# Where the matmul engine reads the number of a tile's expert in a 16-expert stage

## The chip, the cores and the metric

The kernel runs on one core of a Trainium2 chip. The metric is the device time of one launch in microseconds. A core has a matmul engine (TensorE, PE in the profile; its weight loads have a row of their own, PEld), a vector engine (DVE), a scalar engine (ACT), a general engine (POOL) and a sync engine (SP) that issues transfers. Each has its own list of instructions, which its sequencer takes in order. The engines meet through semaphores only.

## The reference, cut to what matters

The program is four layers of attention and feed-forward on 1024 tokens of 256 numbers. The change lies in the feed-forward of the third layer, a mixture of 16 experts of which each token takes four:

```
logits = x2 @ gate_w.T
probs = softmax(logits)
top_w, top_i = top_k(probs, 4);  top_w = top_w / sum(top_w)
gu = einsum('th,eih->tei', x2, w1);  g, u = gu[..., :176], gu[..., 176:]
act = silu(g) * u
down = einsum('tei,ehi->teh', act, w2)
routed = einsum('te,teh->th', wfull, down)
shared = (silu(sg) * su) @ sh_down_w.T
return hid + routed + shared
```

Here `wfull` holds the four weights of a token at its experts' places. The reference runs all experts on all tokens. The kernel runs an expert only on the tokens that chose it.

## The kernel before, in words

Earlier steps write each token's row into a table in memory, sorted by expert. The stage `moe_16` cuts this table into TILES = 47 tiles of up to 128 tokens, each with one expert. Which expert a tile has is known only at run time: the vector engine writes it into `expert_i`, one number for each tile.

All engines walk over the same 63 units in the same order. Units 0 to 9 are halves of the shared expert, units 10 to 56 are the 47 tiles, and units 57 to 62 are the rest of the shared expert. The order of the instructions is written out by hand in each engine's list. In round m the matmul engine does this:

- `up(m)`: the gate product, two matmuls of 352 columns into `psG`. For a tile it waits until the tokens are in `xgT` (semaphore `xgT_ready`), loads the tile's expert number from `expert_i` into a register (line 3737, `value_load`), and uses the register in the address of the weights (line 3745).
- `turn_tokens`: transposes the next tile's tokens (`xg`, brought in by a transfer) into `psX`, line 3752. The vector engine then copies them to `xgT` (line 3637) and raises `xgT_ready`.
- `turn_act(m-1)`: transposes the activations of the unit before (lines 3758 and 3759). The vector engine copies these too (line 3642).
- `down(m-2)`: the down product of the unit two before, two matmuls of 256 columns (lines 3784 and 3785). It uses the expert register of that tile once more.

The scalar engine takes silu of the gate half (line 3700), the vector engine multiplies it with the other half (line 3631), the scalar engine copies the down product out (line 3710) and stores it (line 3705). The sync engine loads the tiles (line 3578), with four buffers.

Of the kernel before, what the change touches and what calls it, by code (L numbers as in the profile page):

```python
# [32 lines left out]
def wait(eng, sem, value):  # L33

    if isinstance(value, (int, np.integer)) and value <= 0:
        return
    eng.wait_ge(sem, value)
# [3136 lines left out]
E2 = 16  # L3174
# [326 lines left out]
TILES = TOP2 * NT // P + E2 - 1  # L3501
# [3 lines left out]
def moe_16(nc, G, A, routes, W2, R):  # L3505

    with ExitStack() as ctx:
# [20 lines left out]
        expert_i, row_i = T.sb("expert_i", [P, 1], I32), T.sb("row_i", [P, 1], I32)  # L3529
# [15 lines left out]
        xg_turned, xgT_ready, up_ready, silu_ready, act_ready, turned, actT_ready = (  # L3545
            T.sem("xg_turned"), T.sem("xgT_ready"), T.sem("up_ready"), T.sem("silu_ready"), T.sem("act_ready"),
            T.sem("turned"), T.sem("actT_ready"))
# [7 lines left out]
        with nc.Block() as block:  # L3555
            @block.sync
            def _(sp):
                shared = A["L2f_shT"].rearrange("p (s j i) -> p j s i", s=2, i=I2)
                for c in range(KC):
                    sp.dma_start(shw[:, c, :].rearrange("p (s i) -> p s i", s=2), shared[c * P:(c + 1) * P, 1, :, :])\  # L3560
                        .then_inc(shared_loaded, 16)
                halves = A["L2f_sdT"].rearrange("(j i) d -> i j d", j=2)
                sp.dma_start(shd[:, :, :], halves[0:P, :, :]).then_inc(shared_down_loaded, 16)
                sp.wait_ge(tails_zeroed, 1)
                sp.dma_start(sht[0:TAIL, :, :], halves[P:I2, :, :]).then_inc(shared_down_loaded, 16)

                rows_of = A["L2f_w2T"].rearrange("e i d -> i e d")
                sp.dma_start(w2[:, :, :], rows_of[0:P, :, :]).then_inc(w_loaded, 16)
                sp.wait_ge(tails_zeroed, 2)
                sp.dma_start(w2t[0:TAIL, :, :], rows_of[P:I2, :, :]).then_inc(w_loaded, 16)  # L3570

                sp.dma_start(R.wq[:, :, :], A["L3_xattn_Wq"].rearrange("(c p) o -> p c o", p=P)).then_inc(R.wq_loaded, 16)

                def load_tokens(i):
                    s = i % NB
                    wait(sp, xg_turned, i - NB + 1)
                    at = sp.value_load(row_i[i:i + 1, 0:1], min_val=0, max_val=ROWS - P)
                    sp.dma_start(xg[s][:, :], G.rows[bass.ds(at, P), :]).then_inc(x_loaded[s], 16)

                sp.wait_ge(listed, 2)  # L3580
                sp.wait_ge(routes.scattered, 16 * B * TOP2)
                for i in range(TILES):
                    load_tokens(i)
# [138 lines left out]
            @block.tensor  # L3722
            def _(pe):
                pe.wait_ge(W2.shared_loaded, 16 * KC)

                experts = {}

                def up(m):
                    wait(pe, act_ready, m - 2)
                    i, n = tile_at(m), half_at(m)  # L3730
                    if i is not None:
                        pe.wait_ge(xgT_ready, i + 1)
                        if i == 0:
                            pe.wait_ge(listed, 2)
                            pe.wait_ge(W2.w1_loaded, 16 * KC)
                            pe.wait_ge(w_loaded, 16 * 2)
                        experts[i] = pe.value_load(expert_i[i:i + 1, 0:1], min_val=0, max_val=E2 - 1)
                    if m == 1:
                        pe.wait_ge(shared_loaded, 16 * KC)
                    for c in range(KC):  # L3740
                        if i is None:
                            x, w = G.ctxT[:, c, n // 2, :], (W2.shared, shw)[n % 2][:, c, :]
                        else:
                            x, w = xgT[i % 2][:, c, :], w1[:, c, bass.ds(experts[i], 1), :].rearrange("p a i -> p (a i)")
                        last = nc.tensor.matmul(psG[m % 3][:, 0:2 * I2], x, w, start=(c == 0), stop=(c == KC - 1))  # L3745
                    last.then_inc(up_ready, 1)

                def turn_tokens(i):
                    pe.wait_ge(x_loaded[i % NB], 16 * (i // NB + 1))
                    wait(pe, xgT_ready, i)  # L3750
                    for c in range(KC):
                        last = nc.tensor.transpose(psXT[:, c, :], xg[i % NB][:, c * P:(c + 1) * P], G.ident[:, :])  # L3752
                    last.then_inc(xg_turned, 1)

                def turn_act(m):
                    pe.wait_ge(act_ready, m + 1)
                    wait(pe, actT_ready, m - 1)
                    nc.tensor.transpose(psT[m % 2][:, 0, :], act_row[m % 2][:, 0:P], G.ident[:, :])
                    nc.tensor.transpose(psT[m % 2][:, 1, :], act_row[m % 2][:, P:2 * P], G.ident[:, :]).then_inc(turned, 1)

                def down(m):
                    pe.wait_ge(actT_ready, m + 1)
                    if m == 0:
                        pe.wait_ge(shared_down_loaded, 16 * 2)
                    i, n, r = tile_at(m), half_at(m), result_at(m)
                    begins, ends = i is not None or n % 2 == 0, i is not None or n % 2 == 1
                    if begins and r == 1:
                        pe.wait_ge(routes.count_taken, B - 1)
                    if begins and r >= 2:
                        last = r - 2  # L3770
                        if last < AHEAD // 2:
                            pe.wait_ge(shared_added, last + 1)
                        elif last < AHEAD // 2 + TILES:
                            pe.wait_ge(yg_ready, last - AHEAD // 2 + 1)
                        else:
                            pe.wait_ge(shared_added, last - TILES + 1)
                    y = psY[r % 2][:, 0:D]
                    if i is None:
                        head, tail = shd[:, n % 2, :], sht[:, n % 2, :]
                    else:  # L3780
                        e = experts.pop(i)
                        head = w2[:, bass.ds(e, 1), :].rearrange("p a d -> p (a d)")
                        tail = w2t[:, bass.ds(e, 1), :].rearrange("p a d -> p (a d)")
                    nc.tensor.matmul(y, actT[m % 2][:, 0, :], head, start=begins, stop=False)
                    nc.tensor.matmul(y, actT[m % 2][:, 1, :], tail, start=False, stop=ends).then_inc(down_done, 1)

                for m in range(UNITS + 2):
                    if m < UNITS:
                        up(m)
                    if AHEAD <= m < AHEAD + TILES - 1:  # L3790
                        turn_tokens(m + 1 - AHEAD)
                    if 0 < m <= UNITS:
                        turn_act(m - 1)
                    if m > 1:
                        down(m - 2)
                    if m == 0:
                        routes.turn(pe, G, B - 1)
                    if m == 1:
                        routes.count(pe, G, B - 2, psY[1][:, 0:E2])
                        routes.logits(pe, G, B - 1)  # L3800
                    if m == 4:
                        routes.count(pe, G, B - 1)
                    if m == AHEAD - 1:
                        turn_tokens(0)
# [177 lines left out]
```

## Time and profile before

| | |
|---|---|
| median of 3 runs | 1829.64 us (1829.42 to 1832.25) |
| profiled execution, own time | 1832.25 us |
| its span in the trace | 1830.5 us |
| PE busy | 1539.7 us, 84% of the span |
| DVE, ACT, POOL busy | 72%, 45%, 35% |
| line 3745 on tiles, PE | 188 passes, 67.9 us, 14.5 us idle before them |

Times in the trace are counted from the span's start. A busy share is an average over the whole program. The stage `moe_16` takes some 200 us of it, from about 1365 to 1563 us. PE's busy time counts a pass until its modelled end, and passes overlap, so idle time of PE is shorter than the time in which it could have begun another pass. How far apart passes start says more. A row "idle before <- issue" is time for which the profile shows no semaphore that PE waited for.

### The profile page before, as it was taken

What the parts mean: (1) busy time and instruction counts of PE and PEld (TensorE: products, weight loads), DVE (VectorE), ACT (ScalarE), POOL (GpSimd) and SP (SyncE); (2) the same over time, 40 slices, a digit from 0 to 9 for tenths busy, and PEclk for the clock granted to TensorE, in tenths of its full rate; (3) what the DMA queues carried; (4) which work ended last, traced back from release to release, by engine and by line L of the source; (5) the groups of instructions that cost most, each with busy time, mean ns of one, the idle gap of its engine ahead of it and who ended that gap; (6) DMA issues with size and microseconds to landing.
All of it is one profiled execution on the core that took longest, in us unless ns stands there. A gap on an engine that the chain in (4) does not pass through costs nothing. (4 is left out here: it accounts for less than half of the span.)

```text
span 1830.5 us, 29179 instructions
## 1 busy us (share of the span) xinstructions
PE 1539.7 (84%) x9134; PEld 1127.3 (62%) x9134; DVE 1326.5 (72%) x3728; ACT 822.1 (45%) x2363; POOL 641.3 (35%) x750
## 2 busy tenths in 40 slices
PE   4798899897456889888897799999978999799994
PEld 3443344464135677666775687888866666688883
DVE  6799878688986998898988347576455333478887
ACT  3133455475454776766776132333331222245552
POOL 1400011476646788877875210111121000421000
PEclk9899999699578999999999899999998999899997
DMA  4255400200949300000000600000045222522110
GB/s 161 59 144 168 154 1 1 86 1 2 160 88 345 115 1 1 1 2 1 1 1 1 203 17 17 13 24 12 13 165 164 87 87 67 206 99 98 70 45 12
DMA packets 103592, 132.50 MB, mean 72 GB/s; under 512 B 14160, under 2 KB 89136, under 8 KB 99472
## 3 DMA queue, kind: packets, MB, share of 16 engines
q1 hardware_dynamic: 87680, 106.23, 18.5%
q0 software_dynamic: 8992, 18.23, 4.1%
q10 hardware_dynamic: 6768, 6.16, 1.0%
q8 instruction: 77, 1.26, 0.3%
q14 instruction: 75, 0.61, 0.1%
HBM read 85.75 MB, written 46.94 MB: 72 GB/s over the span
## 5 line engine op out<-in xcount | busy, mean ns | idle before, releaser
L2458 PE MATMUL l2fa_psQ<-l2fa_xT,l2f_home 128*128 128x128 f32 x1024 | 123.8, 281 | 6.5 <-DMA l2f_home<-in_L2f_kvT 6.5
L2458 PEld LDWEIGHTS l2fa_psQ<-l2fa_xT,l2f_home 128*128 128x128 f32 x1024 | 120.6, 197 | 8.8 <-DMA l2f_home<-in_L2f_kvT 6.9
L653 POOL TENSOR_TENSOR l0f_diag<-g_identb,l0f_mask 128x1024 bf16<-128x1024 bf16 x16 | 32.0, 2030 | 208.5 <-PE l0f_psA L948 194.9
L2964 ACT ACTIVATE l2x_probs<-l2x_psS,l2x_nmax 128x128 f32<-128x128 f32 x256 | 90.9, 375 | 13.7 <-DVE l2x_nmax L2883 13.7
L3247 POOL TENSOR_TENSOR route_rrms<-route_vrms,g_minus_half 128x1 f32<-128x1 f32 x8 | 5.6, 706 | 253.5 <-DVE route_vrms L3269 253.5
L2795 POOL TENSOR_TENSOR l2x_vsm<-l2x_vraw,l2x_smooth_row 128x512 f32<-128x512 f32 x64 | 91.8, 1434 | 0.0
L3822 POOL DMA_INDIRECT routed_rows<-rows,route_slot_of x32 | 31.9, 996 | 170.6 <-DMA rows<-moe_yg 158.8
L2786 POOL TENSOR_TENSOR l2x_probs<-l2x_probs,l2x_rtotal 128x512 f32<-128x512 f32 x64 | 66.6, 1041 | 70.8 <-DVE l2x_rtotal L2889 70.8
L3637 DVE COPY moe_xgT<-moe_psX 128x256 f32<-128x256 f32 x47 | 20.0, 425 | 93.3 <-PE moe_psX L3752 93.3
L3106 PEld LDWEIGHTS l2x_psS<-l2x_kT,l2x_qT 128*128 128x128 f32 x512 | 66.4, 193 | 23.7 <-issue 22.4
L3745 PE MATMUL moe_psG<-l2f_home,moe_xgT 128*128 x188 | 67.9, 484 | 14.5 <-issue 14.5
L1591 ACT ACTIVATE l2fa_probs<-l2fa_psS,l2fa_bias 128x128 f32<-128x128 f32 x128 | 45.3, 366 | 76.7 <-DVE l2fa_bias L1575 76.7
L775 ACT COPY l0f_held<-l0f_psA 128x512 f32<-128x512 f32 x64 | 37.5, 586 | 88.6 <-PE l0f_psA L834 47.8
L1050 POOL TENSOR_TENSOR l1a_probs<-l1a_probs,l1a_rtotal 128x512 f32<-128x512 f32 x64 | 65.3, 1042 | 28.8 <-DVE l1a_rtotal L1088 28.7
L3057 PE MATMUL l2x_psN<-g_ident,l2x_qn 128*128 128x128 f32 x256 | 41.6, 285 | 39.3 <-ACT l2x_qn L2973 22.7
L1134 ACT ACTIVATE l1a_probs<-l1a_psS,l1a_nmax 128x256 f32<-128x256 f32 x128 | 59.0, 473 | 32.4 <-PE l1a_psT L1162 28.8
L931 PE MATMUL l0f_psH<-l0f_wT,l0f_xm 128*128 128x512 bf16 x256 | 67.1, 385 | 5.9 <-DVE l0f_h L748 4.8
L3106 PE MATMUL l2x_psS<-l2x_kT,l2x_qT 128*128 128x128 f32 x512 | 69.6, 279 | 2.1 <-ACT l2x_probs L2964 2.1
L3007 ACT COPY l2x_pT<-l2x_psT 128x512 f32<-128x512 f32 x64 | 37.6, 587 | 73.5 <-PE l2x_psT L3114 73.5
L2458 PE MATMUL l3a_psQ<-l3a_xT,routed_wq 128*128 128x128 f32 x512 | 66.7, 286 | 2.9 <-ACT l3a_qT L2417 2.3
L3122 PE MATMUL l2x_psO<-l2x_pT,l2x_vsm 128*128 128x128 f32 x512 | 67.9, 276 | 1.1 <-issue 1.1
L2768 POOL TENSOR_TENSOR l2x_qrstd<-l2x_qve,g_minus_half 128x4 f32<-128x4 f32 x64 | 66.7, 1041 | 5.3
(543 smaller groups left out, 4637.5 us busy)
## 6 DMA issues: line engine op xcount, KB each, us to landing
rows<-g_row SPq DMA_DIRECT2D x1, 18304.0 KB, 59.9
kT_ctx<-l0f_held SPq DMA_DIRECT2D x32, 256.0 KB, 3.6
v_ctx<-l0f_held SPq DMA_DIRECT2D x32, 256.0 KB, 3.7
l3a_kT<-kT_ctx SPq DMA_DIRECT2D x8, 1024.0 KB, 4.8
l3a_v<-v_ctx SPq DMA_DIRECT2D x8, 1024.0 KB, 5.3
l0f_wrow<-in_L_ffn_w SPq DMA_DIRECT2D x24, 256.0 KB, 3.0
moe_xg<-rows SPq DMA_DIRECT2D x47, 128.0 KB, 2.1
rows<-moe_yg ACTq DMA_DIRECT2D x47, 128.0 KB, 1.7
```

The costliest lines, as they stand in the source:

```text
L931: last = nc.tensor.matmul(psH[:, k, :], xm[b % 2][:, k, c, e, :], wT[:, 2 * e:2 * e + 2, c, :], start=(e == 0 and c == 0), stop=(e == E0 - ...
L1050: nc.gpsimd.tensor_tensor(probs[:, u, j, :, :], probs[:, u, j, :, :], rtotal[:, u, j, :].unsqueeze(2).to_broadcast([P, 2, D]), ALU.mult)\
L1134: last = nc.scalar.activation(probs[:, u, j, m, :], psS[2 * u + j][:, m, :], ACT.Exp, bias=nmax[:, u, j, m:m + 1], scale=1.0, accum_out=to ...
L1591: last = nc.scalar.activation(self.probs[s][:, j, :], self.psS[:, j, :], ACT.Exp, bias=self.bias[:, s, j:j + 1], scale=self.scale, accum_o ...
L2458: last = nc.tensor.matmul(psQ[bank][:, j, :], w[:, c, h * HD:(h + 1) * HD], xT[u][:, c, :], start=(c == 0), stop=(c == KC - 1))
L2768: ins = nc.gpsimd.tensor_tensor(qrstd[:, t % 2, :], qve[:, :], G.minus_half[:, 0:4], ALU.pow)
L2786: nc.gpsimd.tensor_tensor(probs[:, n % 2, :, :], probs[:, n % 2, :, :], rtotal[:, n % 2, :].unsqueeze(2).to_broadcast([P, 4, P]), ALU.mult)\
L2795: nc.gpsimd.tensor_tensor(vsm[:, j % 3, 4 * g:4 * g + 4, :].rearrange("p (g r) d -> p g r d", r=2), vraw[:, j % 2, 2 * g:2 * g + 2, :].uns ...
L2964: last = nc.scalar.activation(probs[:, n % 2, j, :], psS[:, j, :], ACT.Exp, bias=nmax[:, n % 2, j:j + 1], scale=1.0, accum_out=total[:, n ...
L3106: last = nc.tensor.matmul(psS[:, j, :], qT[:, n % 4, j, :], kT[:, n // 2 % 2, 2 * (n % 2) + j // 2, :], start=True, stop=True)
L3122: last = nc.tensor.matmul(psO[:, j, :], vsm[:, n // 2 % 3, 4 * (n % 2) + j, :], pT[:, n % 2, j, :], start=True, stop=True)
L3745: last = nc.tensor.matmul(psG[m % 3][:, 0:2 * I2], x, w, start=(c == 0), stop=(c == KC - 1))
```

## The change

The load of the expert number is moved on the matmul engine. Tile 0's number is loaded before the wait for its tokens. Each later tile's number is loaded right behind the gate product of the tile before, ahead of the transposes of the next tokens. The number of loads (47) and everything else stay as they are.

```diff
+                def load_expert(i):
+                    experts[i] = pe.value_load(expert_i[i:i + 1, 0:1], min_val=0, max_val=E2 - 1)
+
                 def up(m):
                     wait(pe, act_ready, m - 2)
                     i, n = tile_at(m), half_at(m)
                     if i is not None:
-                        pe.wait_ge(xgT_ready, i + 1)
                         if i == 0:
                             pe.wait_ge(listed, 2)
                             pe.wait_ge(W2.w1_loaded, 16 * KC)
                             pe.wait_ge(w_loaded, 16 * 2)
-                        experts[i] = pe.value_load(expert_i[i:i + 1, 0:1], min_val=0, max_val=E2 - 1)
+                            load_expert(0)
+                        pe.wait_ge(xgT_ready, i + 1)
...
                     last.then_inc(up_ready, 1)
+                    if i is not None and i + 1 < TILES:
+                        load_expert(i + 1)
```

On PE, one round in the middle of the tiles, before. The listing names a semaphore by its first holder: `l2fa_row_done` is `xgT_ready`, `l2fa_loaded0` is `act_ready`, `l2fa_loaded2` is `actT_ready`, `l2fa_kv_loaded0` is `yg_ready`, and `l2fa_count_taken` is the arrival of the tile's tokens.

```order
L3752 MATMUL moe_psX<-g_ident,moe_xg 128x128 [waits l2fa_row_done,l2fa_count_taken]
L3752 MATMUL moe_psX<-g_ident,moe_xg 128x128
L3758 MATMUL moe_psT<-g_ident,moe_act_row 128x128 [waits l2fa_loaded2,l2fa_loaded0]
L3759 MATMUL moe_psT<-g_ident,moe_act_row 128x128
L3784 ISA [waits l2fa_kv_loaded0,l2fa_loaded2]
L3784 MATMUL moe_psY<-moe_w,moe_actT 128x256
L3785 REGISTER_ALU
L3785 MATMUL moe_psY<-moe_w2t,moe_actT 128x256
L3737 TENSOR_LOAD moe_expert_i [waits l2fa_row_done,l2fa_loaded0]
L3737 ISA x2
L3745 ISA
L3745 MATMUL moe_psG<-l2f_home,moe_xgT 128x352
```

The load and its two ISA steps stand between the wait for the tokens and the gate product. The same round on PE after the change, where the lines have other numbers (3745 is 3748, 3752 is 3757, 3758 is 3763, 3784 is 3789, and the load is 3729):

```order
L3748 MATMUL moe_psG<-l2f_home,moe_xgT 128x352
L3729 TENSOR_LOAD moe_expert_i
L3729 ISA x2
L3757 MATMUL moe_psX<-g_ident,moe_xg 128x128 [waits l2fa_row_done,l2fa_count_taken]
L3757 MATMUL moe_psX<-g_ident,moe_xg 128x128
L3763 MATMUL moe_psT<-g_ident,moe_act_row 128x128 [waits l2fa_loaded2,l2fa_loaded0]
L3764 MATMUL moe_psT<-g_ident,moe_act_row 128x128
L3789 ISA [waits l2fa_kv_loaded0,l2fa_loaded2]
L3789 MATMUL moe_psY<-moe_w,moe_actT 128x256
L3790 REGISTER_ALU
L3790 MATMUL moe_psY<-moe_w2t,moe_actT 128x256
L3748 ISA [waits l2fa_row_done,l2fa_loaded0]
```

The load has no wait left and stands ahead of the transposes of the next tokens; behind the wait for the tokens only the address of the weights is left. On PE at the first tile, before (the other names are the list of tiles and the loads of the weights):

```order
L3752 MATMUL moe_psX<-g_ident,moe_xg 128x128 [waits l2fa_down_loaded]
L3752 MATMUL moe_psX<-g_ident,moe_xg 128x128
L3737 TENSOR_LOAD moe_expert_i [waits l0f_kv_stored0,l2fa_ones_made,l2fa_numbered,l2fa_row_done,l2fa_loaded0]
L3737 ISA x2
L3745 ISA
```

And after the change:

```order
L3757 MATMUL moe_psX<-g_ident,moe_xg 128x128 [waits l2fa_down_loaded]
L3757 MATMUL moe_psX<-g_ident,moe_xg 128x128
L3729 TENSOR_LOAD moe_expert_i [waits l0f_kv_stored0,l2fa_numbered,l2fa_ones_made,l2fa_loaded0]
L3729 ISA x2
L3748 ISA [waits l2fa_row_done]
```

The wait for the tokens (`l2fa_row_done`) has moved from ahead of the load to behind it.

## Rows read from the trace of the kernel before

**Rows 1.** Windows: busy time, PE's granted clock, DMA share of three stretches.

```profile
core 0: us, PE busy (x) PEld busy (x) DVE busy (x) ACT busy (x) POOL busy (x), PEclk, DMA share, GB/s
1402.00:1543.00 141.00, 127.84 (x558) 85.03 (x559) 46.63 (x139) 31.01 (x90) 0.00 (x0) 1.00 0.27 81
1558.00:1573.00 15.00, 6.77 (x29) 5.58 (x28) 7.44 (x20) 0.59 (x1) 9.51 (x11) 0.67 0.54 186
1098.00:1236.00 138.00, 133.52 (x928) 115.18 (x927) 93.59 (x239) 46.45 (x161) 17.63 (x20) 1.00 0.05 18
```

**Rows 2.** Waits, 1402.3 to 1541.7: total us, times, longest us.

```profile
DVE moe_xgT L3637 <- PE moe_psX L3752: 93.3, 46, 2.8
...
PE moe_psG L3745 <- issue: 14.5, 47, 1.6
```

**Rows 3.** Timeline, one round, 1470.2 to 1473.4: start, duration, engine, line, [idle before].

```profile
1470.27 0.38 PE L3752 MATMUL moe_psX<-g_ident,moe_xg 128*128 128x128 f32 x2
...
1470.49 0.27 PE L3758 MATMUL moe_psT<-g_ident,moe_act_row 128*128 128x128 f32 x1
...
1470.69 0.43 DVE L3637 COPY moe_xgT<-moe_psX 128x256 f32<-128x256 f32 x1 [2.03 <-PE moe_psX L3752]
...
1470.93 0.41 PEld L3785 LDWEIGHTS moe_psY<-moe_w2t,moe_actT 128*128 128x128 f32 x2
...
1471.14 0.59 PE L3785 MATMUL moe_psY<-moe_w2t,moe_actT 128*128 x2
...
1472.01 0.89 PEld L3745 LDWEIGHTS moe_psG<-l2f_home,moe_xgT 128*128 128x128 f32 x4 [0.68 <-issue]
1472.02 1.45 PE L3745 MATMUL moe_psG<-l2f_home,moe_xgT 128*128 x4 [0.28 <-issue]
1473.01 0.14 PEld L3752 LDWEIGHTS moe_psX<-g_ident,moe_xg 128*128 128x128 f32 x1
1473.30 0.27 PE L3752 MATMUL moe_psX<-g_ident,moe_xg 128*128 128x128 f32 x1
```

**Rows 4.** Line 3737, 1402.5 to 1545: ns min/median/max, first and last start.

```profile
L3737 PEldq TENSOR_LOAD <-moe_expert_i x46: 298/306/317, 1404.5 to 1540.8; - x46
L3737 PEldq FUSED_REGOPS  x46: 151/151/156, 1404.9 to 1541.2; - x46
L3737 PEldq SEQ_ASSERT  x46: 18/18/18, 1405.1 to 1541.4; - x46
```

**Rows 5.** PE's sequencer by line, in the round of rows 3.

```profile
L3732 PEldq EVENT_SEMAPHORE  x1: 51/51/51, 1471.2 to 1471.2; - x1
...
L3737 PEldq TENSOR_LOAD <-moe_expert_i x1: 310/310/310, 1471.3 to 1471.3; - x1
...
L3745 PEldq FUSED_REGOPS  x2: 46/46/46, 1471.9 to 1472.0; - x2
...
L3784 PEldq FUSED_REGOPS  x1: 46/46/46, 1472.5 to 1472.5; - x1
```

**Rows 6.** Timeline of PE around the last tile, 1541 to 1553.

```profile
1541.58 1.45 PE L3745 MATMUL moe_psG<-l2f_home,moe_xgT 128*128 x4 [0.28 <-issue]
...
1543.51 0.59 PE L3785 MATMUL moe_psY<-moe_w2t,moe_actT 128*128 x2
1543.94 1.35 PE L3745 MATMUL moe_psG<-l2f_home,g_ctxT 128*128 128x352 f32 x4
...
1546.21 1.35 PE L3745 MATMUL moe_psG<-moe_shw,g_ctxT 128*128 128x352 f32 x4
```

**Rows 7.** Timeline of PE around the first tile, 1395.5 to 1402.5.

```profile
1400.25 0.38 PE L3752 MATMUL moe_psX<-g_ident,moe_xg 128*128 128x128 f32 x2
1402.26 0.56 PE L3745 MATMUL moe_psG<-l2f_home,moe_xgT 128*128 x1 [1.63 <-issue]
```

**Rows 8.** Line 3737 at the first tile, 1401 to 1403.

```profile
L3737 PEldq TENSOR_LOAD <-moe_expert_i x1: 483/483/483, 1401.3 to 1401.3; - x1
```

**Rows 9.** DMA issues: count, KB each, median us from issue to landing.

```profile
moe_xg<-rows SPq DMA_DIRECT2D x47, 128.0 KB, 2.1
```

## The prediction

> **What bounds the kernel now.** The change touches 47 value loads on the matmul engine (PE) in one stage, so I read the windows first. From 1402 to 1543 us PE has passes under way for 127.84 of 141 us, the vector engine is busy for 46.63 and the scalar engine for 31.01, and the granted clock is 1.00, which is 2.4 GHz [rows 1]. The reader is to see that only PE can be the bound by work there, and that it isn't quite full. The waits say the rest: the vector engine waits 93.3 us for the transposed tokens, so it is ahead, and PE stands idle 14.5 us ahead of the gate product for no semaphore that the view names [rows 2].
>
> The timeline of one round shows what that idle time is [rows 3]. A round takes 1473.30 - 1470.27 = 3.03 us. Over all tiles the same comes out: the first tile's gate product starts at 1402.26 [rows 7], the last one's at 1541.58 [rows 6], and 139.32 / 46 = 3.03. Inside a round, the tokens' transposes start at 1470.27, their copy by the vector engine ends at 1470.69 + 0.43 = 1471.12, and the next gate product's weights start only at 1472.01, 0.89 us after that copy. In these 0.89 us stand the wait, which lets go at 1471.2, the load at 1471.3, and the first address for the gate product at 1471.9 [rows 5]. So the round is a closed loop: transposes, copy, wait, load, gate product, next transposes. PE's sequencer holds the load inside it, because it stands behind the wait.
>
> How short can a round be? The rounds of the shared expert behind the tiles have no load and no token transposes, and PE runs them without a gap: 1546.21 - 1543.94 = 2.27 us, with the gate product 0.43 us behind the start of the down product's last two passes [rows 6]. The two token transposes add 1470.49 - 1470.27 = 0.22 [rows 3]. PE's own work is thus 2.49 us a round, and 0.54 of the 3.03 is lost.
>
> **The old place.** The three operations of a load last 306 + 151 + 18 ns, together 0.48 us [rows 4]; with the pauses between them it is some 0.6 to 0.7 us from 1471.3 to 1471.9 [rows 5]. I take 0.65. Without it the gate product's weights could start at 1472.01 - 0.65 = 1471.36. The last weights of the down product end at 1470.93 + 0.41 = 1471.34, and a gate product without a gap would begin its passes at 1471.14 + 0.43 = 1471.57 [rows 3, 6]. Weights that start at 1471.36 take 0.19 and are in just then. So the wait for the tokens, which is what is late next, is met almost exactly. The loop itself would then take 2.38 us: 1.09 from the transposes to 1471.36, and 1473.30 - 1472.01 = 1.29 from there to the next transposes. That is 0.11 less than PE's 2.49, and PE's own work becomes the bound. The old place gives 139.32 - 46 x 2.49 = 24.8 us.
>
> **The new place.** 46 loads now stand between a gate product and the next token transposes. They wait for no semaphore, but they are in the sequencer's order, and behind each are queued those transposes, `turn_act`, `down` and the next wait. No row shows a load with matmuls still to be issued ahead of it, so its cost there has to be bounded. From below it is nothing, if the sequencer does it while PE works off the gate product. A gain is excluded, since the same 46 loads are done. From above all of it shows: 0.65 us plus the 0.41 worked out under the rivals.
>
> The rows speak for the lower end. In the round shown, the sequencer worked out an address for the down product at 1472.5 [rows 5]. PE then still had most of the gate product, which lasts to the transposes at 1473.30, and the four transposes ahead of it [rows 3]. So PE takes matmuls into a queue and its sequencer runs ahead. And the load of that round began at 1471.3, while the down product's passes lasted to 1471.14 + 0.59 = 1471.73: it doesn't wait until PE is done.
>
> The Trainium skill puts it likewise in "Perfetto Trace Analysis", section "Sequencer Loop": engine instructions are pushed into a queue, control instructions run in the sequencer. The same page, section "Per-engine timelines", also has the side that speaks against the change: a sequencer-only instruction must end before the next is fetched, so all that stands behind the load is late by it. By the first alone the new place costs nothing, by the second it costs what sticks out of the queue; no row here shows a load behind a filled queue.
>
> How much would stick out? The wait lets go at 1471.16 at the earliest, 0.04 behind the copy. First and second address follow as before (1471.9 and 1472.0, with the next operation some 0.1 behind), so the load starts near 1471.5 and ends near 1472.15, and the transposes are handed over by 1472.3. PE wants them when? The gate product would run from 1471.57 for 2.27 - 0.43 - 0.66 = 1.18 us (0.66 is 1471.14 - 1470.49, from the activations' transposes to the last two down passes) to 1472.75, and the transposes' weights start 1473.30 - 1473.01 = 0.29 earlier, at 1472.46 [rows 3, 6]. There is some 0.15 us to spare. I take nothing.
>
> **The first tile and the rest.** Tile 0's load took 483 ns [rows 8], and PE stood idle 1.63 us there [rows 7]. It now runs while the tokens are still on their way, and with its two smaller operations (0.17) and pauses (0.18) 0.8 us goes. Behind the last tile the next unit follows its gate product after 1543.94 - 1541.58 = 2.36 instead of 2.27, as the first weights there weren't covered [rows 6]; that is 0.1 more. The other engines have room in 2.49 us: the vector engine works 46.63 / 46 = 1.0 us a round, the scalar engine 0.7 [rows 1]. A tile's transfer takes 2.1 us to land [rows 9]; with four buffers it can start once the tile four before is transposed, nearly four rounds or 10 us ahead. The gathers behind the stage wait for its last store, so all that follows starts earlier by the same amount.
>
> **The sum.** 24.8 + 0.8 + 0.1 = 25.7 us. Against the profiled execution's own time (1832.25, span 1830.5) that gives 1806.5. That execution is the slowest of the three, 2.6 us above the median, and against the median of 1829.64 it gives 1804 us, which I forecast. Its own range is 1801 to 1808. Up, because the weights may come up to 0.1 us late in each of 46 rounds (4.6 us). Either way, because PE's clock is at 0.67 of full speed on the mean from 1558 to 1573, where PE has little work [rows 1]: half of its 6.77 busy us there, some 3 us, hang on when it falls and rises.
>
> **Rivals.**
> First, *the token loop binds* rather than PE: the load's end or the copy comes 0.1 to 0.2 us late. For it speaks that both slacks (0.11 and 0.15) are small. A round of 2.6 gives 139.32 - 119.6 = 19.7, plus 0.8: 1809 us.
>
> Second, *the load can start only when the last gate pass is on PE*, that is, with nothing left to issue. In the old place that was always so: the down product's last weights end at 1471.34 and the load starts at 1471.3 [rows 3, 5]. The transposes' weights would then start 0.1 + 0.65 + 0.15 = 0.90 us after the last gate weights instead of 0.29, uncovered (0.1) where they are covered now (0.29): their passes come at 1.00 instead of 0.59, and a round takes 2.49 + 0.41 = 2.90. The gain is 46 x 0.13 + 0.8 = 6.8: 1823 us. Against it speaks the address at 1472.5 with a full queue, though that is another operation.
>
> Third, *slower*: the load waits until the gate product has ended. The last gate pass ends 1.45 - 0.70 = 0.75 after its weights start (1472.02 + 1.45, and 1472.01 + 0.89 - 0.19). The load then begins 0.65 later than under the second rival, and a round takes 3.55: 46 x 0.52 = 24 us more, less 0.8, which is 1853 us. This sits in the loop, since the transposes behind the load are its first link. It decides from where the load starts 0.23 us behind the last gate weights, for then the delay eats the 0.54. Against it speaks that the load ran beside the down product's passes.
>
> That the fuller stretch costs PE its clock is a fourth, small one: from 1098 to 1236 PE had passes under way for 133.52 of 138 us at 1.00 [rows 1].
>
> **Chances.** Forecast 0.78; token loop 0.09; load behind the last issue 0.06; slower 0.05; clock or something that I don't see 0.02. From 1801 to 1811 the first two are covered. What a measurement of this kernel tells from no change is 0.2%, or 3.7 us: the first three cases are all faster by more than that, so 0.93 faster, 0.02 the same, 0.05 slower.
>
> **What would show it.** After the change a round in the middle of the tiles should take 2.49 us from token transposes to token transposes, with no idle time ahead of the gate product or the transposes; tiles 0 to 46 should take some 114.5 us. The load should start while gate passes are still to come. If the idle time has moved ahead of the transposes (line 3757), the second or the third rival holds, told apart by the round's length, 2.90 or 3.55. If it stays ahead of the gate product, the loop binds. I'm wrong if the stretch shrinks by 25 us and the whole program doesn't: then a later stage took it back.

## The result and the profile after

| | before | after |
|---|---|---|
| median | 1829.73 us (4 runs) | 1804.18 us (4 runs, 1798.09 to 1809.5) |
| profiled execution, own time | 1832.25 us | 1809.5 us |
| its span | 1830.5 us | 1807.7 us |

The ratio is 0.9849 with a 95% interval of 0.982 to 0.9878, so 22 to 33 us faster. Forecast were 1804 us, in a range of 1801 to 1811.

The windows come first again. The stretch is that from the first tile's gate product to the last one's, in the kernel after (columns as in rows 1):

```profile
1400.30:1514.70 114.40, 114.40 (x552) 87.96 (x553) 46.51 (x139) 30.59 (x89) 0.00 (x0) 1.00 0.33 100
```

PE has passes under way in all of the 114.40 us, where it had 127.84 of 141 before [rows 1]. The vector and the scalar engine do the same work as before in less time. The waits in that stretch, of the kernel after:

```profile
DVE moe_xgT L3637 <- PE moe_psX L3757: 68.0, 46, 1.8
...
PEld moe_psX L3757 <- issue: 7.1, 46, 0.2
PE moe_psG L3748 <- DVE moe_xgT L3637: 0.7, 1, 0.7
```

The 14.5 us that PE stood idle ahead of the gate product [rows 2] are gone. Only the first tile's wait for its tokens is left, 0.7 us where 1.63 stood [rows 7], and it now has the token copy as its releaser. The vector engine still waits for the transposes, 68.0 us instead of 93.3, as its round has become shorter. The 7.1 us of the weights are 0.15 us a round between the two weight loads of the transposes, where PE's passes run on.

One round in the timeline of the kernel after, to be laid beside rows 3:

```profile
1471.18 0.38 PE L3757 MATMUL moe_psX<-g_ident,moe_xg 128*128 128x128 f32 x2
...
1471.60 0.42 DVE L3637 COPY moe_xgT<-moe_psX 128x256 f32<-128x256 f32 x1 [1.48 <-PE moe_psX L3757]
...
1472.05 0.59 PE L3790 MATMUL moe_psY<-moe_w2t,moe_actT 128*128 x2
...
1472.27 1.00 PEld L3748 LDWEIGHTS moe_psG<-l2f_home,moe_xgT 128*128 128x128 f32 x4
...
1472.48 1.35 PE L3748 MATMUL moe_psG<-l2f_home,moe_xgT 128*128 x4
...
1473.37 0.14 PEld L3757 LDWEIGHTS moe_psX<-g_ident,moe_xg 128*128 128x128 f32 x1
1473.67 0.27 PE L3757 MATMUL moe_psX<-g_ident,moe_xg 128*128 128x128 f32 x1
```

From transposes to transposes it is 2.49 us. The gate product's weights start 0.25 us behind the token copy's end (1471.60 + 0.42), where they started 0.89 behind it [rows 3], and there is no idle time ahead of the gate product or the transposes. What PE's sequencer did in that round, by line:

```profile
L3740 PEldq EVENT_SEMAPHORE  x1: 51/51/51, 1472.1 to 1472.1; - x1
...
L3748 PEldq FUSED_REGOPS  x2: 46/46/46, 1472.2 to 1472.3; - x2
...
L3729 PEldq TENSOR_LOAD <-moe_expert_i x1: 317/317/317, 1472.4 to 1472.4; - x1
L3729 PEldq FUSED_REGOPS  x1: 151/151/151, 1472.8 to 1472.8; - x1
L3729 PEldq SEQ_ASSERT  x1: 18/18/18, 1473.0 to 1473.0; - x1
...
L37 PEldq EVENT_SEMAPHORE  x2: 51/51/51, 1473.1 to 1473.2; - x2
```

The load starts at 1472.4, before the first gate pass (1472.48), with all four passes still to come. It is through by 1473.1, when the sequencer turns to the transposes, and PE loads their weights at 1473.37.

Where did the time go? Of the two profiled spans, 22.8 us:

| | before | after | difference |
|---|---|---|---|
| to the tile stage's first product | 1367.7 | 1366.6 | -1.1 |
| from there to the last attention stage's first transposes | 198.9 | 173.1 | -25.8 |
| from there to the end | 263.9 | 268.0 | +4.1 |

The stage with the change gained what was forecast for it. The last attention stage and what follows took 4.1 us more, though no instruction there has changed. That is the question for the experiments, beside the reasons for the 25.8.

### The profile page after: what moved, and what is told of

It is laid out like the page before. It is cut to its first block and busy times, and to the rows that moved or that the text cites. A ratio compares the mean times of both kernels' runs of the same rounds, so it can differ in the third digit from the quotient of the medians.

```text
span 1807.7 us, 29137 instructions
## 1 busy us (share of the span) xinstructions
PE 1529.8 (85%) x9092; PEld 1137.2 (63%) x9134; DVE 1327.3 (73%) x3728; ACT 820.9 (45%) x2363; POOL 640.7 (35%) x750
## 5 line engine op out<-in xcount | busy, mean ns | idle before, releaser
L2496 PE MATMUL l2fa_psY<-l2fa_wo,l2fa_oT 128*128 128x256 f32 x256 | 62.9, 390 | 8.6 <-DVE l2fa_oT L2375 8.6
L291 POOL TENSOR_TENSOR g_next_rstd<-g_next_ve,g_minus_half 128x1 f32<-128x1 f32 (+3 forms) x14 | 10.7, 764 | 167.6 <-DVE g_next_ve L281 149.9
```

The costliest lines, as they stand in the source:

```text
L2496: last = nc.tensor.matmul(psY[:, :], oT[:, i % 2, j, :], wo[:, 4 * i + j, :], start=(i == 0 and j == 0), stop=(i == QUADS - 1 and j == 3))
```

## The experiments

In all of them "rounds" are from token transposes to token transposes. A kernel marked "same set" was run in one set with the kernel on the line above it, between the same runs of the kernel before. Kernels that are not in the table were timed in a single execution.

| kernel | median, us | ratio to before, 95% interval |
|---|---|---|
| after, again | 1804.75 | 0.9844 (0.9808 to 0.988) |
| load ahead of the wait (same set) | 1804.65 | 0.9846 (0.9805 to 0.9888) |
| padded | 1800.86 | 0.9835 (0.9801 to 0.987) |
| kept busy (same set) | 1800.58 | 0.9825 (0.9798 to 0.9853) |
| after, third time | 1808.87 | 0.9884 (0.9859 to 0.9908) |
| kept busy, again (same set) | 1800.57 | 0.9837 (0.9816 to 0.9857) |
| before, kept busy | 1826.86 | 0.9972 (0.9956 to 0.9988) |

**The load ahead of the wait, in its own round.** This undoes one part of the change: the load goes back to its round and stays ahead of the wait.

```diff
-                            load_expert(0)
+                        load_expert(i)
                         pe.wait_ge(xgT_ready, i + 1)
...
-                    if i is not None and i + 1 < TILES:
-                        load_expert(i + 1)
```

> Each tile's number is loaded in its own round again, at the old place but for one line: ahead of the wait for the tokens rather than behind it. Theory (what cost 0.54 us a round was that the load stood behind the wait, inside the loop of transposes, copy, wait and gate product): PE's sequencer has nothing to do from the down product's addresses to the wait, some 0.95 us, and the load of 0.65 fits in: rounds of 2.49 us and the changed kernel's time, 1802 to 1806 us. Rival (the gain comes from the load standing under the gate product's passes, a long stretch of queued work; with the down product's passes queued it can't start until they are issued): the load starts where it started before, rounds of 3.0 us, 1829 us.

The rounds are 2.49 us and the time is that of the changed kernel. The load's start and a part of the timeline of PE around it:

```profile
L3729 PEldq TENSOR_LOAD <-moe_expert_i x1: 322/322/322, 1450.6 to 1450.6; - x1
```

```profile
1450.12 1.35 PE L3748 MATMUL moe_psG<-l2f_home,moe_xgT 128*128 x4
1451.30 0.38 PE L3755 MATMUL moe_psX<-g_ident,moe_xg 128*128 128x128 f32 x2
...
1452.60 0.76 PE L3748 MATMUL moe_psG<-l2f_home,moe_xgT 128*128 x2
```

At 1450.6 PE is in the gate product of the tile before. The load is in the program behind the transposes and the down product, which PE starts only at 1451.30 and later. So a value load doesn't wait for matmuls ahead of it that are still to be issued. That is the row that the prediction lacked, and it settles its second rival. It also shows that the place behind the gate product is not what brings the gain: the order of load and wait is.

**Two loads behind the wait.** The kernel before, with the number loaded twice; the down product uses the second one.

```diff
-                experts = {}
+                experts, again = {}, {}
...
                         experts[i] = pe.value_load(expert_i[i:i + 1, 0:1], min_val=0, max_val=E2 - 1)
+                        again[i] = pe.value_load(expert_i[i:i + 1, 0:1], min_val=0, max_val=E2 - 1)
...
-                        e = experts.pop(i)
+                        e = again.pop(i)
```

> The kernel before with the number loaded twice, one load behind the other, both behind the wait for the tokens. Theory (the whole load lies in the loop): each load costs its 0.65 us in full, as PE is empty by then: rounds of 3.68 us, 46 x 0.65 = 30 us more in the stage and 0.7 at the first tile, 1860 us. Rival (the idle time ahead of the gate product is mostly the copy's or the address's, and the load covers it): rounds stay at 3.0 to 3.2 us, under 1838 us.

One execution took 1862.86 us. PE's idle time ahead of the gate product grew from 14.5 us [rows 2] to 51.8, by the waits of this kernel:

```profile
PE moe_psG L3746 <- issue: 51.8, 46, 2.3
```

Rounds are mostly 3.87 us, the shortest 3.67, against 3.68 expected. The second load of each pair lasts longer than the first in most rounds, by the rows of the two lines:

```profile
L3737 PEldq TENSOR_LOAD <-moe_expert_i x46: 299/306/317, 1399.1 to 1572.6; - x46
...
L3738 PEldq TENSOR_LOAD <-moe_expert_i x46: 302/490/536, 1399.7 to 1573.3; - x46
```

A load behind the wait shows in full: 3.03 + 0.65 is 3.68, and with 0.18 more for the longer one 3.86.

**Two loads behind the gate product.** The same doubling in the changed kernel, in `load_expert`; again the down product uses the second one.

```diff
-                experts = {}
+                experts, again = {}, {}
...
                     experts[i] = pe.value_load(expert_i[i:i + 1, 0:1], min_val=0, max_val=E2 - 1)
+                    again[i] = pe.value_load(expert_i[i:i + 1, 0:1], min_val=0, max_val=E2 - 1)
...
-                        e = experts.pop(i)
+                        e = again.pop(i)
```

> The changed kernel with the number loaded twice, one load behind the other, both behind the gate product. Theory (a load there is hidden only as long as the sequencer hands over the token transposes before PE has worked off the gate product; the trace shows the next operation behind the load at 0.66 us after the load's start and 0.29 us ahead of the transposes' weights): the second load sticks out and the loop runs through the sequencer: 0.35 from the wait to the first load, 2 x 0.66, 0.25 to the transposes' passes, 0.88 to the next wait, a round of 2.8 us; 46 x 0.31 = 14 us more than the changed kernel, about 1818 us. Rival 1 (loads behind queued work are free): rounds of 2.49 us, 1804 us. Rival 2 (each load costs its own time, and the first is hidden for another reason): rounds of 3.14 us, 1834 us.

One execution took 1821.26 us. Rounds are 2.67 to 3.05 us, 2.86 on the mean. The waits of this kernel say where it sticks out, ahead of the transposes:

```profile
PEld moe_psX L3758 <- issue: 32.3, 46, 0.9
PE moe_psX L3758 <- issue: 6.4, 29, 0.4
```

The weights of the transposes wait 32.3 us instead of 7.1. So the new place isn't free, it has room for one load. The expected 2.8 came out near, but its parts didn't: here the first load of the pair lasts 0.47 us in the median instead of 0.31, and the shortest round, with two loads of the usual length, was 2.67. There only 0.18 of the second load's 0.65 us showed.

**The load behind the transposes.** The load is moved once more, from behind the gate product to behind `turn_tokens`.

```diff
-                    if i is not None and i + 1 < TILES:
-                        load_expert(i + 1)
...
                         turn_tokens(m + 1 - AHEAD)
+                        load_expert(m + 1 - AHEAD)
```

> The next tile's number is loaded behind the token transposes rather than ahead of them, so the load is out of the way from the gate product to the transposes. Theory (any place will do at which the sequencer has 0.66 us to spare until PE or a wait needs it): rounds of 2.49 us, about 1804 to 1809 us for one execution, with the sequencer's next operations (the waits and the down product's addresses) 0.66 us later than PE's transposes allow but ahead of the down product's weights. Rival (only the place behind the gate product hides it): rounds of 2.6 us or more, at least 5 us slower than the changed kernel.

The rounds are 2.49 us again: three places, one result in the tile stage. The one execution took 1798.4 us, less than the 1804 to 1809 expected, and the tile stage explains nothing of that, as it took as long as in the changed kernel; nor does the last attention stage (267.9 us). What is less lies ahead of both: the tile stage's first product started at 1355.97 us, and at 1366.64 in the trace of the changed kernel, though no instruction there differs.

**The first tile alone.** The kernel before, with only tile 0's load ahead of its wait. It was made from the changed kernel, by putting all other loads back behind their waits.

```diff
                         pe.wait_ge(xgT_ready, i + 1)
+                        if i > 0:
+                            load_expert(i)
...
-                    if i is not None and i + 1 < TILES:
-                        load_expert(i + 1)
```

> The kernel before with the first part of the change alone: tile 0's number is loaded ahead of the wait for its tokens, all others behind the wait as before. Both theories: rounds of 3.02 to 3.03 us; the first gate product 33.4 to 33.7 us behind the stage's first product instead of 34.6, so 0.9 us less; the whole within the spread of the kernel before.

From the stage's first product to the first gate product it took 33.7 us (1361.66 to 1395.34), against 34.6 before (1367.69 to 1402.26): 0.9 us, as in the changed kernel (1366.64 to 1400.30). Its rounds are 3.02 us. The whole took 1823.66 us in its one execution, 8.6 us under the profiled one of the kernel before. Of that, 6.0 us lie ahead of the tile stage (its first product starts at 1361.66 instead of 1367.69) and 1.8 in the last attention stage (262.1 us against 263.9); the edit touches neither.

**The changed kernel and the kernel before again.** No edit; they ask what an execution takes beyond the tile stage.

> The changed kernel once more. Theory: the move itself is worth 25.7 us in the stage with the 47 tiles (rounds of 2.49 us in place of 3.03, and 0.9 us at the first tile), the same in every execution, and whatever an execution takes more or less than 1804 us comes from outside the stage, from stretches in which PE's granted clock is at 0.5. So: rounds of 2.486 us again, 114.4 us from the first gate product to the last, a median of 1802 to 1806 us, and the difference to the trace before, beyond 25.7, lies where the two traces have half-rate stretches at different places. Rival: the stage after the tiles is slower for good because of the change (about 4 us given back): then the last attention stage takes 264 us again as in the first trace of the changed kernel, against 260 before.

> The changed kernel a third time, on the same chip and between the same runs as the next one. Both theories: rounds of 2.486 us, a median of 1802 to 1807 us, single executions from 1795 to 1810.

> The kernel before once more, for a second trace. Theory: rounds of 3.03 us and 139.3 us from the first gate product to the last again; the last attention stage 264 us, if the fall of PE's clock behind the tile stage hangs on the program's own course, or anything from 262 to 267, if it differs from execution to execution. The rival that the change slows that stage for good asks for 264 or less here and 267 in every trace with the short rounds.

Between the gate products the tile stage was the same to 0.1 us each time: 114.4 us and 139.3 us from the first to the last. The last attention stage was not. The windows of its first 45 us, from 9 us ahead of its first transposes, for the first trace before, the second trace before and the changed kernel, in this order:

```profile
1557.60:1602.60 45.00, 32.76 (x221) 29.69 (x221) 19.21 (x47) 12.87 (x43) 17.71 (x20) 0.85 0.61 214
```

```profile
1553.80:1598.80 45.00, 32.77 (x195) 29.92 (x195) 17.50 (x43) 10.75 (x34) 17.23 (x20) 0.77 0.55 191
```

```profile
1530.70:1575.70 45.00, 32.72 (x207) 29.77 (x207) 18.70 (x46) 11.43 (x36) 17.68 (x20) 0.81 0.58 198
```

The last number but two is PE's granted clock: 0.85, 0.77 and 0.81, a mix of the two levels 1.2 and 2.4 GHz. The stage to the end took 263.9, 270.0 and 268.0 us (268.0 and 266.9 in the two other traces of the changed kernel). The recorded text above counts 264 and 260 for the changed kernel and the kernel before; from the first transposes, as here, they are 268.0 and 263.9. Thus the kernel before has the stage at 264 and at 270, with the same instructions, and 270 is more than the 262 to 267 that were expected of it (the execution took 1834.58 us). The rival of a stage that the change slows for good falls.

**Padded.** Two wasted matmuls ahead of the gate product of tile 20; they are overwritten at once.

```diff
+                        if i == 20 and c == 0:
+                            for _ in range(2):
+                                nc.tensor.matmul(psG[m % 3][:, 0:2 * I2], x, w, start=True, stop=True)
```

> The changed kernel with two wasted matmuls of 352 columns (four passes, 1.18 us of PE) ahead of one tile's gate product, in the middle of the tiles; the results are overwritten. It asks where some 3 us of the gain went in the traces of the changed kernel: their last attention stage takes 267 us from its first transposes to the end, against 264 in the trace before and 262 with two loads behind the wait. Theory (PE's clock): in the changed kernel PE falls to half rate 2.8 to 3.0 us behind the tile stage's last pass, has a second half-rate stretch 23 us into the attention stage (1.5 us lost) and another at 224 us (1.3 us or more); the fall hangs on when the stage ends, and with an end 1.2 us later it comes some 5 us behind the last pass, as with two loads behind the wait: then the attention stage takes 262 us and the whole is some 3 to 4 us faster in the trace although PE does more, about 1805 us for the profiled execution against 1808 to 1809.5. Rival (the attention stage is slower because the tile stage ends sooner, by its transfers or gathers): it stays at 267 us, and the kernel is 1.2 us slower.

The tile stage took 1.2 us more (115.6 us between the gate products), and the last attention stage 262.0 us instead of 267 to 268. The window as above, of this kernel:

```profile
1527.20:1572.20 45.00, 32.80 (x238) 29.93 (x238) 20.10 (x49) 13.45 (x44) 17.63 (x20) 0.92 0.61 215
```

The granted clock is 0.92 and the profiled execution took 1800.03 us. More work ahead of it, and the stage is 5 to 6 us faster in this trace, at a higher clock, whose fall comes at another point of the program. This isn't a version to rely on: its single executions reach from 1796.06 to 1813.81 us, whether by the place of the fall or by the time ahead of the tile stage.

**Kept busy.** PE's last pass of the tile stage starts 7.3 us ahead of the next stage's first transposes, in the timeline of the kernel after:

```profile
1532.25 0.59 PE L3790 MATMUL moe_psY<-moe_sht,moe_actT 128*128 128x256 f32 x2
1539.74 0.69 PE L2443 MATMUL l3a_psO<-g_ident,l3a_xr 128*128 128x128 f32 x2 [6.89 <-DVE l3a_xr L2345]
```

Nine wasted matmuls fill most of that gap; nothing reads them.

```diff
                     if m == AHEAD - 1:
                         turn_tokens(0)
+
+                pe.wait_ge(xgT_ready, TILES)
+                for _ in range(9):
+                    nc.tensor.matmul(psX[:, 0:2 * I2], G.ctxT[:, 0, 0, :], W2.shared[:, 0, :], start=True, stop=True)
```

> The changed kernel with nine wasted matmuls of 352 columns (5.3 us of PE) behind the tile stage's last product, where PE otherwise waits 7.2 us for the next stage; their results are not used. Theory (PE's clock): with PE at work there the fall to half rate comes later or not at all, and the start of the last attention stage, which runs some 9 us at half rate now, gains: 260 to 263 us for that stage against 267, and the whole 4 to 6 us faster, about 1800 us median, if the passes end ahead of the gathers. Rival (the start of that stage waits for its transfers and gathers, whatever the clock): 266 to 267 us, no change.

> The changed kernel with the nine wasted matmuls behind the tile stage again, to compare it with the changed kernel in one set of runs. Theory (they spare part of the half-rate time at the start of the last attention stage and the later stretches at 23 and 224 us): a median of 1799 to 1802 us, 3 to 5 us below the changed kernel, and a narrower spread. Rival (the 1800.6 us seen were chance, as the changed kernel's own executions reach from 1795 to 1810): the two medians within 2 us of each other.

The timeline and the window of the second of these runs:

```profile
1524.67 5.49 PE L3813 MATMUL moe_psX<-l2f_home,g_ctxT 128*128 128x352 f32 x18
1531.61 0.44 PE L2443 MATMUL l3a_psO<-g_ident,l3a_xr 128*128 128x128 f32 x2 [1.45 <-DVE l3a_xr L2345]
```

```profile
1522.60:1567.60 45.00, 38.14 (x265) 33.14 (x265) 20.97 (x52) 13.54 (x45) 17.66 (x20) 1.00 0.61 215
```

The granted clock is 1.00 through the start of the stage (0.92 in the first run), and from its first transposes to the end it takes 261.7 us (262.8). The median was 1800.58 and 1800.57 us in two sets. In the set shared with the changed kernel it is 8.3 us below it, more than the 3 to 5 expected, and the two intervals against the kernel before don't overlap (0.9837, 0.9816 to 0.9857, against 0.9884, 0.9859 to 0.9908). Against the changed kernel's medians in its other two sets (1804.18 and 1804.75) it is 3.6 and 4.2 us. Of the 12.3 us between the two profiled executions of the shared set, 6.3 lie in the last attention stage and 5.8 ahead of the tile stage, which the nine matmuls don't touch. The padded kernel's median is only 0.3 us higher; what sets this version apart is the narrower spread, 1795.1 to 1803.88 us in ten executions against 1796.06 to 1813.81 in six.

**The kernel before, kept busy.** The same nine matmuls without the change.

> The kernel before with the same nine wasted matmuls behind the tile stage; nothing of the change in it. Theory (the move is worth 25.7 us in the tile stage and the wasted matmuls act on PE's clock behind it, each for itself): rounds of 3.03 us, the last attention stage at 262 to 263 us, a median near 1800.6 + 25.7 = 1826 us, that is 2 to 6 us below the kernel before. Rival (the wasted matmuls help only where the tile stage ends as in the changed kernel): no gain, 1830 us or more.

The median is 1826.86 us, the stage to the end 260.3 us in the trace, and the ratio 0.9972. With the nine matmuls on both sides, the two medians differ by 1826.86 - 1800.57 = 26.3 us. They come from two sets; by the ratios to the kernel before (0.9972 and 0.9837) the move of the load is worth 1.35%, some 24.7 us.

**All traces together.** The granted clock in the first 45 us of the last attention stage, as above, and the time from its first transposes to the end:

| granted clock | stage to the end, us | traces |
|---|---|---|
| 1.00 | 260.3 and 261.7 | before, kept busy; kept busy, again |
| 0.92 | 261.9 to 262.8 | two loads behind the wait; padded; the first tile alone; kept busy |
| 0.85 | 263.9 | before |
| 0.81 | 266.7 to 268.0 | after, three times; load ahead of the wait; load behind the transposes; two loads behind the gate product |
| 0.77 | 270.0 | before, again |

The lower the clock, the longer the stage, whichever kernel ran. The time ahead of the tile stage differs too, with the same instructions: its first product starts between 1355.97 and 1367.69 us in these traces.

## Why the prediction came out, step by step

**What bounds a round.** Right. The closed loop (transposes, copy, wait, load, gate product) was the bound before. Two loads behind the wait made each round longer by a whole load, and a single load at any of three places ahead of the wait gave 2.49.

**PE's own work is next.** Right: 2.49 us forecast from the shared expert's rounds [rows 3, 6], 2.486 measured in nearly every round, 114.45 us between the gate products against 114.5 forecast.

**The new place.** Right that it costs nothing, and the argument from the address at 1472.5 [rows 5] held. The room to spare was mis-sized. Forecast was 0.15 us; the operation behind the load comes at 1473.1, 0.3 us ahead of the transposes' weights at 1473.37 (the forecast counted up to the hand-over of the transposes, which lies a little later). The doubled load tells more: its shortest round was 2.67 instead of 2.49, so 0.65 - 0.18 = 0.47 us of the second load found room. The rule in "Perfetto Trace Analysis", section "Sequencer Loop", of the Trainium skill, that engine instructions go to a queue while control instructions run in the sequencer, agrees: a load ran at 1450.6 with the transposes and the down product ahead of it still to start at 1451.30. The other side, which the prediction took from section "Per-engine timelines" of the same page of the Trainium skill (a sequencer-only instruction must end before the next is fetched), agrees too, in the two loads behind the gate product: 32.3 us of waiting ahead of the transposes.

**The first tile.** 0.8 us forecast, 0.9 measured in two kernels (33.7 us to the first gate product instead of 34.6), and 1.2 in the second trace of the changed kernel (33.4).

**The sum.** 25.7 us forecast for the stage, 25.8 measured between the profiled executions, and 24.7 to 26.3 between the two kernels that were kept busy. That the first median, 1804.18 us, lies 0.2 us from the forecast is in part luck: its four executions reach from 1798.09 to 1809.5, and the third set's median is 4.7 us higher, more than the 3.7 us by which the prediction told a change from none.

**The clock behind the stage.** This is the term that was mis-sized. The prediction put some 3 us either way on when PE's clock falls and rises behind the tiles. The traces show the last attention stage from 260.3 us (clock at 1.00 from the start) to 270.0 (0.77), so 10 us from end to end, always longer at a lower clock. In the three traces of the changed kernel the stage lay at 267 to 268, 3 to 4 us above the trace before; in the median of the first set that was not to be seen. The forecast's own range of 1801 to 1808 was therefore too narrow for a median of few executions: the third set gave 1808.87. The whole range held all three. Single executions of the changed kernel went from 1794.83 to 1811.95 us. To that the time ahead of the tile stage adds its share, which stands in no term of the prediction: 11.7 us between the earliest and the latest start of the stage in the traces.

**Rivals.** The token loop didn't bind, as there was no idle time ahead of the gate product. The load behind the last issue and the load behind the gate product's end fell by the load's start, at 1472.4 with all four passes to come. That the fuller stretch costs the clock fell too: 1.00 at 114.40 of 114.40 us.

What stays open is how far the fall is a matter of chance. Within one program the padded kernel's single executions differ by 18 us, and only one of them has a trace. All six traces with the load ahead of the wait on every tile and no matmuls added are at 0.81, the four others without added matmuls at 0.77 to 0.92. So it isn't excluded that the change, besides its gain in the tile stage, makes one place of the fall more frequent; the three sets put the whole change at 25.6, 25.3 and 21.5 us. What moves the start of the tile stage is open too.

## What to carry to other kernels

A load of a register from memory belongs ahead of the wait that closes a loop, not behind it. Look in the timeline for idle time with no releaser, and in the sequencer's own rows for what stands between the wait and the first use; here 0.65 us of it cost 0.54 us a round. The place needs no fine choice as long as the sequencer has the time to spare before the engine or another wait needs it, so count that time and don't put two loads where there is room for one. And where a matmul engine idles between two stages, compare its granted clock behind the gap across several executions before a difference of a few us there is put down to a change.

## What the runs showed of the hardware that was not expected

- A TENSOR_LOAD of PE's sequencer takes 0.31 us where there is one in a round. Where two follow each other, one of them takes 0.47 to 0.49 in the median and up to 0.58: the second behind the wait, the first behind the gate product. Why is open; no run told it apart.
- A kernel with 1.2 us more matmuls ahead of it ran its last stage in 262.0 us instead of 267 to 268 in the one trace there is, with PE's clock at 0.92 instead of 0.81 of full speed in the stage's first 45 us. Over all 14 traces the stage took 260.3 us at 1.00 and 270.0 at 0.77.
- Behind 6.89 us in which PE was idle, the next stage began with PE partly at half rate: 0.81 of full speed over its first 45 us. With 5.49 us of wasted passes in that gap it was at 0.92 and, in two traces, at 1.00; without them no trace showed more than 0.92.
